# Dense adjacency from edges: window products of three destination nodes instead of two

### Which function is being tuned?

```python
def _weighted_neighbor_mean(x, src, dst, w):
    msgs = x[dst] * w[:, None]
    agg = segment_sum(msgs, src, num_segments=x.shape[0])
    wsum = segment_sum(w, src, num_segments=x.shape[0])
    return agg / maximum(wsum, 1e-12)[:, None]

def _sage_layer(x, src, dst, w, W, b):
    neigh = _weighted_neighbor_mean(x, src, dst, w)
    return relu(concatenate([x, neigh], axis=1) @ W.T + b)

# _L0_gnn_ref: two _sage_layer, rows scaled to unit norm
x = _layernorm(x + _L0_gnn_ref(x, stack([src, dst]), edge_weight, ...))
# _L1_gnn_ref: per edge sum_b coef[etype, b] * (x[src] @ weight[b]) * norm, summed by dst, + bias, relu
x = _layernorm(x + _L1_gnn_ref(x, src, dst, edge_type_32, edge_weight1, ...))
```

### What does the change do?

A window is now three destination nodes, and 2,100 windows take the place of 3,136. The three rows of a window (3 x 6,272 = 128 x 147 numbers) are seen as 128 rows of 147, so the product is 128x147: the first one-hot has 128 columns, the second 147. A batch is 12 windows (175 batches), in two groups of 6, with three products to a PSUM bank. Of a batch's first one-hots, VectorE compares 8, ScalarE weights 5 of these, VectorE 3, and GpSimd makes 4 whole. A store now moves rows of 588 bytes instead of 512. The prologue computes the keys by division (nine whole-table VectorE operations in place of three), counts for 18 blocks of windows instead of 25, stores the records in one transfer, and drops a second load of the destinations and one check on it. A window of three nodes with over 128 edges spills into one of six extra windows; the new functions find these between batches 20 and 90, and their partial rows are added by giving copies of the three nodes' features to spare rows of the feature table, once for each sage layer.

```diff
-M1 = WIN * HI
-WBLK = -(-NWIN // P)
-GROUP = 8
-BATCH = 16
-RING1 = 32
-BY_ACT = 8
-BY_POOL = 5
+WIN = 3
+GROUP = 6
+BATCH = 2 * GROUP
+NWIN = 2100
+PER_BLOCK = 10 * BATCH
+WBLK = -(-NWIN // PER_BLOCK)
+BANK_WINDOWS = GROUP // 2
+LOWS = WIN * NPAD // P
+PLACED = BANK_WINDOWS * LOWS
+RING1 = 2 * BATCH
+BY_ACT = 5
+BY_POOL = 4
 ON_DVE = BATCH - BY_POOL
-ROW_GROUPS = [range(0, 5), range(5, 11), range(11, 18), range(18, 25)]
+WHOLE_ROWS, OVER_ROWS = divmod(NPAD, LOWS)
+EXTRAS = 6
+REGULAR = -(-N // WIN)
+LAST_REGULAR = (REGULAR - 1) * WIN
+FIRST_EXTRA = REGULAR - (WBLK - 1) * PER_BLOCK
+EXTRA_ROW = REGULAR * WIN - NFULL * P
+ROW_GROUPS = [range(0, 4), range(4, 8), range(8, 13), range(13, 18)]
 BY_SIGN = ROW_GROUPS[2][0]
...
 
 def windows_in(k):
-    return min(P, NWIN - k * P)
+    return min(PER_BLOCK, NWIN - k * PER_BLOCK)
...
-        A_d = nc.dram_tensor("adjacency", [NWIN, M1, P], F32).ap()
-        A_rows = A_d.rearrange("w (d h) c -> (w d) (h c)", d=WIN)
+        A_d = nc.dram_tensor("adjacency", [NWIN, P, LOWS], F32).ap()
+        A_rows = bass.AP(A_d.tensor, 0, [[NPAD, NWIN * WIN], [1, NPAD]])
-        rec_d = nc.dram_tensor("edge_records", [E, 3], F32).ap()
+        rec_d = nc.dram_tensor("edge_records", [TBLK * P * P, 3], F32).ap()
...
-        S1 = cut(3136, RING1 * M1).rearrange("p (r m) -> p r m", m=M1)
-        S2 = cut(6272, RING1 * P).rearrange("p (r c) -> p r c", c=P)
-        ST = cut(10368, 3 * BATCH * P).rearrange("p (s r) -> p s r", s=3)
+        S1 = cut(3136, RING1 * P).rearrange("p (r m) -> p r m", m=P)
+        S2 = cut(6272, RING1 * LOWS).rearrange("p (r c) -> p r c", c=LOWS)
+        ST = cut(10368, 3 * BATCH * LOWS).rearrange("p (s r) -> p s r", s=3)
...
-            sp.dma_start(bass.AP(rec_d.tensor, 0, [[3 * P, P], [3 * P * P, 12], [1, 3 * P]]), REC[:, 0:12, :]).then_inc(s_recd, 16)
-            sp.dma_start(bass.AP(rec_d.tensor, 3 * 12 * P * P, [[3 * P, TAIL], [1, 3 * P]]), REC[0:TAIL, 12, :]).then_inc(s_recd, 16)
-            sp.dma_start(bass.AP(rec_d.tensor, 3 * WHOLE * P, [[3 * P, 1], [1, 3 * HALF_TILE]]), REC[TAIL:TAIL + 1, 12, 0:3 * HALF_TILE]).then_inc(s_recd, 16)
-            sp.dma_start(NATD2i[:, 0:12, :], blocks_of(dst, P, P)).then_inc(s_nat2, 16)
-            sp.dma_start(NATD2i[0:TAIL - 1, 12, :], tiles_of(dst, P + 12 * P * P, TAIL - 1, P)).then_inc(s_nat2, 16)
-            sp.dma_start(NATD2i[TAIL - 1:TAIL, 12, 0:HALF_TILE], tiles_of(dst, WHOLE * P, 1, HALF_TILE)).then_inc(s_nat2, 16)
+            sp.dma_start(bass.AP(rec_d.tensor, 0, [[3 * P, P], [3 * P * P, TBLK], [1, 3 * P]]), REC).then_inc(s_recd, 16)
...
             for n in range(NWIN // BATCH):
                 sp.wait_ge(s_ev, (BATCH // GROUP) * (n + 1))
                 sp.dma_start(A_d[n * BATCH:(n + 1) * BATCH].rearrange("w q c -> q w c"),
-                             ST[0:M1, n % 3, :].rearrange("p (w c) -> p w c", c=P)).then_inc(s_st[n % 3], 16)
+                             ST[:, n % 3, :].rearrange("p (w c) -> p w c", c=LOWS)).then_inc(s_st[n % 3], 16)
+                if n == 120:
+                    sp.wait_ge(s_extra, 1)
+                    sp.wait_ge(s_x, 32)
+                    nodes = nc.values_load_multi_w_load_instructions(
+                        extra_nodes[0:1, 0:EXTRAS], engines=(mybir.EngineType.SP,), min_val=0, max_val=LAST_REGULAR - WIN,
+                        skip_runtime_bounds_check_because="the table holds numbers kept below the last window's")[1]
+                    for j, node in enumerate(nodes):
+                        row = EXTRA_ROW + WIN * j
+                        sp.dma_start(X[row:row + WIN, NFULL, :], x[bass.ds(node, WIN), :]).then_inc(s_xe, 16)
...
                 pool.wait_ge(s_idx2, 1 + [g for g in range(len(ROW_GROUPS)) if k in ROW_GROUPS[g]][0])
+                if k == WBLK - 1:
+                    pool.wait_ge(s_extra, 1)
...
@@ -729,7 +766,7 @@
                     pool.wait_ge(s_bmm, (n - 1) * BATCH // GROUP)
                 for i in range(ON_DVE, BATCH):
                     v, r = n * BATCH + i, n % 2 * BATCH + i
-                    last = nc.gpsimd.tensor_scalar(S1[:, r, :], iota[:, 0:M1], K1T[:, v:v + 1], WWT[:, v:v + 1], ALU.is_equal, ALU.mult)
+                    last = nc.gpsimd.tensor_scalar(S1[:, r, :], iota[:, 0:P], K1T[:, v:v + 1], WWT[:, v:v + 1], ALU.is_equal, ALU.mult)
                 last.then_inc(s_pw, 1)
...
@@ -839,7 +876,7 @@
 
                 if q == 0:
                     act.wait_ge(s_hot, n + 1)
-                for i in (range(0, 4), range(4, BY_ACT))[q]:
+                for i in (range(0, BY_ACT // 2), range(BY_ACT // 2, BY_ACT))[q]:
                     v, r = n * BATCH + i, n % 2 * BATCH + i
                     nc.scalar.activation(S1[:, r, :], S1[:, r, :], ACT.Copy, scale=WWT[:, v:v + 1]).then_inc(s_wa, 1)
...
                 for i in range(windows_in(k) // GROUP):
-                    g = k * P // GROUP + i
+                    g = k * PER_BLOCK // GROUP + i
                     n, q = divmod(g, BATCH // GROUP)
                     if n + 1 < NWIN // BATCH:
                         weighted(n + 1, q)
                     act.wait_ge(s_bmm, g + 1)
                     if q == 0 and n >= 3:
                         act.wait_ge(s_st[n % 3], 16 * (n // 3))
-                    nc.scalar.activation(ST[0:M1, n % 3, q * GROUP * P:(q + 1) * GROUP * P],
-                                         PS[0:M1, q * GROUP * P:(q + 1) * GROUP * P], ACT.Copy).then_inc(s_ev, 1)
-                    if i == 4 and k < TBLK:
+                    nc.scalar.activation(ST[:, n % 3, q * GROUP * LOWS:(q + 1) * GROUP * LOWS].rearrange("p (b c) -> p b c", b=2),
+                                         PS[:, q * 1024:(q + 1) * 1024].rearrange("p (b c) -> p b c", b=2)[:, :, 0:PLACED], ACT.Copy).then_inc(s_ev, 1)
+                    if i == 8 and k < TBLK:
...
@@ -886,6 +923,15 @@
                 n = nb * P
                 act.wait_ge(s_hT, c + 1)
                 nc.scalar.activation(XT[:, cols(at, nb)], bank(7, n), ACT.Relu, bias=bcol[:, 0:1]).then_inc(s_h1T, 1)
+                if c == len(CHUNKS) - 1:
+                    act.wait_ge(s_extra, 1)
+                    nodes = nc.values_load_multi_w_load_instructions(
+                        extra_nodes[0:1, 0:EXTRAS], engines=(mybir.EngineType.Activation,), min_val=0, max_val=LAST_REGULAR - WIN,
+                        skip_runtime_bounds_check_because="the table holds numbers kept below the last window's")[1]
+                    act.wait_ge(s_h1T, len(CHUNKS))
+                    for j, node in enumerate(nodes):
+                        to = (REGULAR + j) * WIN
+                        nc.scalar.activation(XT[:, to:to + WIN], XT[:, bass.ds(node, WIN)], ACT.Copy).then_inc(s_hx, 1)
...
+            def next_rows():
+
+                pe.wait_ge(s_extrac, 6)
+                pe.wait_ge(s_idx2, len(ROW_GROUPS))
+                nc.tensor.matmul(bank(5, WBLK, 160), AFTER, cnt[:, 3, :], start=True, stop=True).then_inc(s_next, 1)
+
+            def full_ordered():
+
+                pe.wait_ge(s_full, 1)
+                here = slice(0, PER_BLOCK)
+                nc.tensor.matmul(bank(5, WBLK, 192), EARLIER[here, :], FULL[here, :], start=True, stop=False)
+                for k in range(WBLK - 1):
+                    left = WBLK - 1 - k
+                    last = nc.tensor.matmul(bank(5, left, 193 + k), ones[here, :], FULL[here, k:k + 1].to_broadcast([PER_BLOCK, left]),
+                                            start=False, stop=(left == 1))
+                last.then_inc(s_order, 1)
+
+            def extras_picked():
+
+                pe.wait_ge(s_found, 1)
+                here = slice(0, PER_BLOCK)
+                for k in range(WBLK):
+                    last = nc.tensor.matmul(bank(5, 4, 224)[0:EXTRAS, :], OF_SLOT[here, k, :], FOUND[here, k, :], start=(k == 0), stop=(k == WBLK - 1))
+                last.then_inc(s_picked, 1)
+
+            def extras_moved():
+
+                pe.wait_ge(s_pickc, 1)
+                nc.tensor.matmul(bank(5, 4, 232), AT_EXTRA[0:EXTRAS, :], PICKED, start=True, stop=True)
+                nc.tensor.matmul(bank(5, EXTRAS, 240)[0:1, :], PICKED[:, 2:3], ident[0:EXTRAS, 0:EXTRAS], start=True, stop=True).then_inc(s_moved, 1)
+
+            extras = {2: next_rows, 4: full_ordered, 6: extras_picked, 8: extras_moved}
             keys_transposed(0)
             for k in range(WBLK):
                 if k + 1 < WBLK:
                     keys_transposed(k + 1)
+                if k in extras:
+                    pe.wait_ge(s_ntc, copies_to(k))
+                    pe.wait_ge(s_loc, k)
+                    extras[k]()
                 for i in range(windows_in(k) // GROUP):
-                    g = k * P // GROUP + i
+                    g = k * PER_BLOCK // GROUP + i
                     n, q = divmod(g, BATCH // GROUP)
                     if q == 0:
                         pe.wait_ge(s_s2, n + 1)
-                        pe.wait_ge(s_wa, BY_ACT * n + 4)
```

(157 more changed lines are left out.)

10 lines of the change are left out of this document (4 added, 6 removed).

### What did one profiled run look like?

One profiled execution on the slowest core, in us unless ns is written; L12 is line 12 of the kernel. 1 busy time (PEld: TensorE's weight loads), 2 busy tenths in 40 slices (PEclk: granted clock), 3 DMA queues, 4 the chain that ended last, 5 costly groups with the idle time before them and its releaser, 6 DMA issues.

```text
span 3692.2 us, 52095 instructions
## 1 busy us (share of the span) xinstructions
PE 3274.9 (89%) x16799; PEld 2214.2 (60%) x16910; DVE 2446.1 (66%) x4629; ACT 1353.2 (37%) x3439; POOL 2408.4 (65%) x2636
## 2 busy tenths in 40 slices
PE   3999999998998998999999789998888989888964
PEld 3899999996543333444434366666666656666654
DVE  7999999996686665202113277777777777777742
ACT  5999999994000000001001233323323323332320
POOL 5888888883005556444453177777777777777775
PEclk6999999999999999999999899999999999998965
DMA  6677777778879999999999523333332333233222
GB/s 185 193 204 205 207 208 208 208 204 258 282 241 251 239 249 246 258 282 277 278 279 295 166 72 74 76 77 78 77 83 72 85 78 80 75 81 77 77 75 51
DMA packets 531569, 619.53 MB, mean 168 GB/s; under 512 B 72272, under 2 KB 458438, under 8 KB 531190
## 3 DMA queue, kind: packets, MB, share of 16 engines
q1 hardware_dynamic: 477679, 527.85, 50.3%
q0 software_dynamic: 53616, 88.30, 9.8%
HBM read 447.09 MB, written 168.85 MB: 167 GB/s over the span
## 4 chain that ended last, share of the span: by engine, by line
PE 41%; ACT 19%; DVE 14%; DMA 10%; issue 8%; POOL 6%; DVEq 3%; POOLq 0%; SPq 0%
PE PS L1230 20%; ACT arena L844 12%; DMA arena<-adjacency 9%; PE PS L1283 8%; ACT arena L860 6%; POOL arena L796 6%; PE PS L1326 4%; DVE H L1748 4%; DVE XT L1768 3%; PE PS L1345 2%; DVE arena L1777 2%; PE PS L1309 2%; DVEq L1752 2%; PE PS L1118 2%; DVEq L1768 1%
## 5 line engine op out<-in xcount | busy, mean ns | idle before, releaser
L796 POOL DMA_INDIRECT arena<-x_table,rec x1170 | 1203.5, 1029 | 378.6 <-issue 341.1
L775 POOL DMA_INDIRECT sorted_records<-arena x398 | 454.7, 1143 | 639.1 <-PE PS L1230 568.3
L1118 PE MATMUL PS<-arena 128*98 128x128 f32 x6272 | 760.8, 278 | 46.7 <-DVE arena L1507 13.0
L1118 PEld LDWEIGHTS PS<-arena 128*98 128x98 f32 x6272 | 707.7, 166 | 96.3 <-issue 50.6
L732 POOL TENSOR_SCALAR arena<-iota,H,arena 128x98 f32<-128x98 f32 x980 | 674.1, 701 | 91.3 <-PE PS L1118 88.8
L1230 PE MATMUL PS<-arena,X 128*128 128x512 f32 (+1 forms) x1274 | 542.1, 579 | 55.9 <-DMA arena<-adjacency 55.7
L844 ACT ACTIVATE arena<-arena 128x98 f32<-128x98 f32 x1568 | 583.3, 687 | 12.7 <-DVE arena L1505 12.7
L1283 PE MATMUL PS<-H,X 128*128 128x512 bf16 x1365 | 463.4, 418 | 129.4 <-DVE H L1748 124.6
L1230 PE MATMUL PS<-arena,H 128*128 128x512 f32 (+1 forms) x1274 | 532.7, 572 | 20.4 <-DMA arena<-adjacency 20.2
L860 ACT ACTIVATE arena<-PS 98x1024 f32<-98x1024 f32 x392 | 520.0, 1327 | 12.0 <-PE PS L1118 11.7
L1686 DVE TENSOR_TENSOR arena<-arena 128x1536 f32<-128x1536 f32 (+1 forms) x192 | 343.9, 1791 | 173.2 <-DMA arena<-adjacency 166.8
(11 more groups left out here) (259 smaller groups left out, 3045.4 us busy)
## 6 DMA issues: line engine op xcount, KB each, us to landing
arena<-adjacency SPq DMA_DIRECT2D x294, 768.0 KB, 7.5
adjacency<-arena SPq DMA_DIRECT2D x196, 784.0 KB
arena<-adjacency SPq DMA_DIRECT2D x98, 832.0 KB, 6.4
arena<-x_table,rec POOLq DMA_INDIRECT x1170
XT<-sorted_source_rows SPq DMA_DIRECT2D x105, 128.0 KB
arena<-in_edge_type SPq DMA_DIRECT2D x232, 48.0 KB
arena<-in_edge_type SPq DMA_DIRECT2D x232, 32.0 KB
XT<-sorted_relations SPq DMA_DIRECT2D x420, 8.0 KB
```

The source lines that it names most:

```text
L775: pool.indirect_dma_start(rec2_d, bass.IndirectOffsetOnAxis(ap=SLOT[:, t:t + 1], axis=0), R4[:, t, :], None).then_inc(s_scat, 16)
L796: pool.indirect_dma_start(G[:, n % HELD_UNITS * UNIT_TILES + i, :], None, x1_d, bass.IndirectOffsetOnAxis(ap=SRC[:, t:t + 1], axis=0)).the ...
L1118: last = nc.tensor.matmul(bank(2 * q + j // 4, P, j % 4 * P)[0:M1, :], S1[:, r, :], S2[:, r, :], start=True, stop=True)
```

### How long did it take before?

| what | us or share |
|---|---|
| time, median of 3 (lowest to highest) | 3694.53 (3688.86 to 3701.72) |
| the profiled execution: its time, its span | 3693.9, 3692.2 |
| whole span, busy: PE, DVE, ACT, POOL | 89%, 66%, 37%, 65% |
| 92 to 860 us (768.00 us), busy: PE | 737.69 |
| the same, DVE | 738.13 |
| the same, ACT | 762.30 |
| the same, POOL | 673.67 |
| the same, DMA share, GB/s | 0.70, 205 |
| the same, granted TensorE clock | 1.00 |

### What did the forecast say?

VectorE was taken to bound the adjacency build before and after: 128 us less there, against about 8 for the search, 5 for copies and register loads and 4 for the prologue, gave -111 us, so 3,585 us (3,550 to 3,645).

### Did it help?

Slower: a run takes 2.8% more time than it did.

| | before | after |
|---|---|---|
| time, median of 8 each (lowest to highest), us | 3695.10 (3688.86 to 3702.15) | 3797.02 (3790.94 to 3812.47) |
| the profiled execution's span, us | 3692.2 | 3798.6 |

The change made the kernel slower: ratio 1.0276, 95% interval 1.0258 to 1.0293. The page after begins as follows (busy time of each engine; of the 40 slices the rows of DMA share and of what was moved; the queues; the chain of waits, by engine and by line).

The account below looks back on a forecast made before the run.

Parts of the forecast that it names:

- reckoned the store by its bytes: Store in the adjacency build: by bytes, a batch's 1536 packets need 3.1 us on 16 engines and hide.
- the other way: Store in the build: a 588-byte packet costs two of 28 ns, 5.4 us a batch, time near 3,860 us; slower: 0.07.
- that of VectorE, TensorE and GpSimd as forecast: Adjacency build, each batch after the change: VectorE 3.76 us, TensorE 3.32 us, GpSimd at most 3.6 us.
- VectorE's sum for a batch: Adjacency build after the change: VectorE's three operations on 1764, 1024 and 384 elements take 3.76 us a batch.
- 656 were forecast: Adjacency build after the change: 175 batches at 3.75 us take 656 us, 128 us less than before.
- the search for overfull windows: In the build: some 25 small linked operations, TensorE waiting on some, add about 8 us.
- 196 x 4.0 = 784: Adjacency build before the change: 196 batches of 4.0 us take about 784 us.
- VectorE set the pace of the kernel before: Adjacency build before: VectorE is the limit, idle 15 us in 400, while PE needs 3.85 us a batch and POOL 3.43.
- its sum of 4.02 us: Build before: VectorE's three operations by mean times, 2.28 + 1.28 + 0.455 = 4.02 us for a 4.0 us batch.
- The prologue grew: Prologue: six more whole-table operations, fewer counts and one check fewer; it grows by 0 to 8 us, say 4.
- The 5 us for the copies between the layers: At the layer's end: the copies, together with the register loads, add about 5 us.
- GpSimd, forecast at up to 3.6 us a batch: Adjacency build after the change: GpSimd makes four one-hots of 128 columns, at most 3.6 us a batch, closely following VectorE.

Follow-up runs that it names:

- run 85: Not a label ("that run", then "85 batches"): the changed kernel storing a partition's twelve rows as one 7,056-byte run; 3487.91 us against 3651.08 before.

### Why was the prediction wrong?

The forecast was 3,585 us, 111 less than before; the kernel took 3,797, 102 more.

**The main cause: the stored rows begin at addresses that aren't multiples of 32 bytes.** With windows of three nodes a row of the product is 147 float32, 588 bytes, and the rows lie packed in memory, so seven of eight begin off a boundary of 32 bytes, counted from the start of the matrix (588 n is a multiple of 32 only for every eighth n). Before, each row was 512 bytes and begun on a boundary of 512. A row of the store then took 28 ns of one DMA engine; after the change, 55.7 ns in the mean. A batch has 1,536 of them for 16 engines: 1,536 x 55.7 / 16 = 5.3 us by that, and 5.06 us a batch measured (the records of one engine overlap, so its share comes to 106%), where VectorE needs 3.76. With the same 588-byte rows begun on multiples of 640 bytes a row took 31.4 ns and the build's last product began at 711 us; with every row moved by 48 bytes, and nothing else changed but the chip, 55.5 ns and 938 us.

**The step that failed.** The prediction reckoned the store by its bytes: rows of 588 bytes for those of 512, 3.1 us a batch, hidden behind VectorE. It named the other way, that such a row costs two of the old ones, reckoned 5.4 us a batch and 3,860 us for it, and gave it 7%. The price came out nearly so, at 5.06 us and 3,797, but not for that reason, which is luck. The condition it named for it, the size, was not the right one: rows of 512 bytes begun 48 bytes behind a boundary took 54.7 ns, rows of 576 bytes begun on multiples of 64 took 30.0, and rows of 544 bytes begun on multiples of 32 took 29.1. Nor does each row cost two: in the changed kernel, between 400 and 700 us, the median row took 31 ns, and a fifth of them, at over 64 ns, made half of the total. The trace of before couldn't have priced this: every row of its store began alike, so its 28 ns stood for one alignment only. Where no row of a profile shows the new case, 7% was too little for it.

The Trainium skill, "DMA: Bandwidth & Descriptors", Specifications, puts the least transfer for full rate at 512 bytes. The runs don't bear that out: rows of 588 bytes begun on the boundary moved 588 / 31.4 = 18.7 bytes in a ns of one engine, packed ones 10.6, and runs of 7,056 bytes 25.6 (76.06 MB in 0.620 x 16 x 300 us). The Trainium skill, the same page, "How a descriptor splits into AXI transactions", says that a descriptor begun off a 256-byte boundary costs extra beats, 25 against 18 for 576 bytes at one such start; it speaks of bytes that are fetched, and these rows are written. The runs don't show that boundary for stores: rows of 576 bytes begun on multiples of 64 (three of four off a boundary of 256) took 30.0 ns, no more than the aligned 512 bytes of before by their bytes (28 x 576 / 512 = 31.5), and rows begun off 32 bytes took 1.8 times the aligned ones (55.5 / 31.4).

**How the store reached the end of the kernel.** Each engine's busy time fell (that of VectorE, TensorE and GpSimd as forecast), and none of it counted: ScalarE's copies out of PSUM waited 138 us in 400 for a store to free a staging buffer, TensorE then 102 us for these copies, and VectorE and GpSimd 112 and 141 us for TensorE to free theirs. The build took 889.4 us from its first to its last product, against 806.3. The rest of the 106 us between the two profiled executions is small: 6.4 us in which the last stores land, 3.6 in the prologue, and 13 spread over the passes and the relational layer, about as much as executions of one kernel differ (3688.86 to 3702.15 us before).

**What was right, and what was luck.** VectorE's sum for a batch, 1.98 + 1.22 + 0.56 = 3.76 us, was measured as 1.985 + 1.224 + 0.549. With the store out of the way (the twelve rows of a partition sent as one run of 7,056 bytes) the 175 batches took 647.0 us, where 656 were forecast with 8 more for the search of overfull windows. That run was 4.4% faster than the kernel before on the same chip (3487.91 against 3651.08 us, ratio 0.9556, interval 0.9540 to 0.9573): 163 us, more than the 111 forecast. If the build of before took 806 us on that chip too, as it did in its trace from another, 22 of these 52 us are there, where 196 x 4.0 = 784 had been reckoned, and 17 in the new build. In that run the matrix lies in memory in another order than the passes expect, so it prices the rest of the change and does not compute the layer.

Between 400 and 700 us of that run 85 batches took 3.53 us each, less than VectorE's sum, whose operations overlap in the records. The first ten batches took 4.7 us each, and the four tens in which the search runs together some 11 us more than the tens that follow them (8 forecast for the search).

That VectorE set the pace of the kernel before is not what its trace shows. Between 400 and 800 us VectorE was idle for 15 us and ScalarE for none that shows (its records overlap), and the chain of waits ran almost wholly through ScalarE's weighting (L844) and its copies (L860):

```profile
L844 ACT ACTIVATE arena<-arena 128x98 f32<-128x98 f32 x797 | 312.4, 765 | 0.0
L860 ACT ACTIVATE arena<-PS 98x1024 f32<-98x1024 f32 x200 | 280.8, 1404 | 0.0
```

```profile
by line: ACT arena L844 62.7%; ACT arena L860 31.1%; issue 3.1%; ACT H L826 2.6%; ACT arena L826 0.5%; ACT rec L836 0.2%
```

VectorE needed nearly the same time, so its sum of 4.02 us fitted the batch of 4.0 by luck. The change lightened ScalarE too: with the long runs it was busy for 270 us of 300, and 95% of the chain lay on VectorE. No run changed ScalarE's work alone.

**Smaller terms.** The prologue grew by 3.6 us (4 forecast). The 5 us for the copies between the layers don't show: from the last product of the first layer's passes to the first of the second's it was 2.1 us before and 1.0 after. GpSimd, forecast at up to 3.6 us a batch, needed 4 x 0.797 = 3.2 us in the changed kernel and 4 x 0.871 = 3.5 us where the rows went out in long runs, as much as the batch of 3.53 us there (busy 297 us of 300): little is left below that without relieving GpSimd as well.

**What stays open.** Two kinds of starts off the boundary were run: all at 16 within 32 bytes (the two shifts by 48), and the mixed multiples of 4 of the packed rows. Whether every other offset costs the same, whether a row that begins off the boundary and ends on it pays, and whether loads pay likewise, no run here shows. The single packets show the cost as stalls of some rows; what stalls them stays open. The boundaries are counted from the start of the matrix, whose own address no trace gives. No run both began its rows on the boundary and let the passes read the whole adjacency, so what a mended kernel would take is not measured.

### What carries over to other kernels?

When a change alters the length of the rows that a store writes, work out where in memory each row begins before reckoning by bytes: packed rows of 588 bytes cost 55.7 ns in the mean, the same rows begun on a multiple of 640 bytes 31.4. And when one engine's work gets shorter, write down what each other resource needs for the new, shorter period and from which row that price comes; a price that was measured for one shape and one alignment is a guess for another, and deserves the odds of one. Where the chain of waits behind the engines' idle time ends in a DMA, look at the mean time of one packet, not at GB/s: the share of time in which the DMA engines were busy rose from 0.71 to over 1 while the GB/s fell from 207 to 182. And read from the chain of waits, not from a sum of mean durations alone, which engine sets the pace.

### What did the runs show of the hardware?

Rows of a store that begin off a boundary of 32 bytes in device memory (seven of eight of the packed ones, all of those shifted by 48 bytes) took 54.7 to 55.7 ns of a DMA engine in the mean for 512 to 588 bytes; rows that begin on it took 28 to 31.4 ns. An end off the boundary costs nothing by itself: rows of 588 bytes that begin on the boundary end off it and took 31.4 ns. The cost hardly grew with the length (54.7 ns for 512 bytes, 55.5 for 588), and it came as stalls: the median row begun 48 bytes off took 35 ns, and the 22% above 64 ns made half of the time. With rows of 7,056 bytes, every second of which also began off the boundary, the store no longer held the batches up: 259 GB/s went through at 62% of the engines, where 182 GB/s filled them in the changed kernel.

A one-hot of 128 x 128 on GpSimd took 797 ns in the changed kernel, where VectorE was busy for 71% of the time, and 871 ns with the long runs, where it was busy for 100%; a 98-wide one had taken 701 ns before, beside 96%. Its time rose with its neighbours' load; that VectorE is the one that costs it is not shown, since TensorE and ScalarE were busier too.
